# Attention and FFN block on eight cores: LayerNorm of the tokens in another order, and one piece of a ternary cut moved from head 13 to head 14

## The chip, the cores and the metric

The kernel runs as one program on all eight NeuronCores of one Trainium2 chip. No core talks to another: cores 0 to 3 work on the first sequence of the batch, cores 4 to 7 on the second, and each core computes 256 of the 1024 query rows. The metric is the time on the device in microseconds of the slowest of the eight cores. Three runs of the kernel before gave 358.34, 359.16 and 359.54 us, so the median is 359.16 us. Engines are named as in the profile: PE is TensorE, PEld its weight loads, DVE is VectorE, ACT is ScalarE, POOL is GpSimd, SP issues the DMAs.

## The reference

Everything is float32. x is 2 x 1024 x 512, with 16 heads of 128, and a hidden size of 1365.

```python
x = x + _layernorm(attention(_layernorm(x)))     # q, k, v per head; scores * 128**-0.5; causal; softmax; W_O summed over heads
x = x + _layernorm(ffn(_layernorm(x)))           # ffn: silu(x w1q) * (x w3q) @ w2q
# ternary_quant(w): s = mean(|w|); q = clip(round(w / s), -1, 1) * s
```

Layer norms have no weights: (x - mean) / sqrt(var + 1e-5) over the 512 columns. The three weights of the FFN are cut to -1, 0 or 1 times their mean absolute value, and that cut is computed in the kernel too.

## The kernel before, in words

**Splitting of numbers.** PE multiplies in a rounded float32 (fp32r). Each operand is kept as a high part, the rounded value, and a low part, the remainder. ACT writes the high part (a Copy, the helpers that end in `_hi`), DVE or POOL the low part (a subtraction, helpers in `_lo`). A product is three terms: high x high, high x low, low x high.

**The opening.** Each core normalises all 1024 tokens of its sequence, in eight tiles of 128 tokens x 512 columns (`xin`, which shares its memory with the ternary weights and is called `ternary_f` in the trace). For tile n: SP loads it; DVE takes its statistics (`x_statistics`, lines 801 and 804); POOL turns the variance into 1/sqrt(var + eps) in two small instructions (`x_rstd_of`, lines 576 and 579), for as many tiles at once as `VARIANCES` says; then the norm is applied in place, by DVE (`early_norm`, line 808) for the tiles in `VECTOR_NORMS`, or by ACT (`x_norm`, line 663) for those in `SCALAR_NORMS`, which need one more small POOL instruction (`x_shift_of`, line 585). PE transposes the tile by four products with the identity (`x_transpose`, line 1091) into one of five PSUM banks, ACT writes the high part (`x_hi`, line 668) and DVE the low part (`x_lo`, line 823) into `tokens`. Between these PE runs products of nothing (`keep_busy`, line 1077), whose results nobody reads: each is one float32 product of the identity by itself and appears in the trace as two passes.

When tiles 0 to 3 are done PE computes the values of the first pair of heads from them, V(0,0) and V(0,1), 48 products at line 1149. They need the low part of w_v (`first_v_lo`, line 813). Then tiles 4 to 7 are transposed, and the keys K(0,0) of head 0 follow at line 1108. They need the low part of w_k (`first_k_lo`, line 818), and the queries after them need the low parts of all eight tiles. ACT, DVE and POOL each work through their own list in the order it is written, and an instruction that waits holds up all that stand behind it.

**The heads.** The order of PE, DVE and ACT over the 16 heads comes from three lists (`steps`, `vector_steps`, `scalar_steps`). On DVE the step S of a head is the maximum over scores, P the addition that packs two blocks of probabilities (line 949), T the low part of the transposed probabilities (line 955), K, Q and V the low parts of keys, queries and values, and Y, in odd heads, the low part of the products of probabilities and tokens (lines 893 and 895). PE computes Y in four chunks. The first and the fourth share the bank tp0, so PE starts the fourth only when DVE has read the first. POOL computes the low parts of w_k and w_q for a later head (`kq_lo`, line 590).

**The ternary cuts.** The 22 pieces of w1 and w3 are cut during heads 8 to 13 on DVE. `ternary(k)` is a comparison (line 882) and a `scalar_tensor_tensor` (line 884), both on 128 x 512 numbers in SBUF. `CUT_COUNT` gives the pieces of each head and `ROOM` the steps after which they stand: in an odd head up to four after S of block 2 and the rest after T of block 2; in heads 10 and 14 up to four after S of block 2.

## Time and profile before

| | us |
|---|---|
| median of three runs | 359.16 (358.34 to 359.54) |
| the profiled execution | 358.91 |
| span of its slowest core, core 3 | 357.1 |
| spans of the eight cores | 355.6 to 357.1 |
| PE busy on core 3 | 346.1, 97% of the span |
| DVE, ACT, POOL busy | 264.1, 158.5, 93.8 |

The profile is of one execution. Its own time is 358.91 us, and 1.8 us of that lie outside the span of the slowest core, which runs from its first to its last instruction. Start times are counted from the start of each core's span. In a row of the timeline the number in brackets is how long the engine sat idle before the instruction, with what ended the wait.

### The profile page before, as it was taken

To read this page: it belongs to the slowest core of one execution; us is meant where nothing else is said; L and a number is where in the kernel's file an instruction comes from. 1 tells how busy PE (TensorE), PEld (TensorE's weight loads), DVE (VectorE), ACT (ScalarE), POOL (GpSimd) and SP (SyncE) were. 2 spreads that over 40 slices of the span, in tenths; PEclk is the share of its full clock that TensorE was granted. 3 is DMA by queue.
4 is the path that set the end of the run, shared out by engine and by line. 5 is a ranking of instruction groups with operands and counts; after the bars stand their busy time and mean duration, and the time that the engine had idled before them with its cause. 6 is when DMAs were issued, how large, how long until landed. Compare 5 with 4: busy or idle time off the path is not lost.

```text
span 357.1 us, 5275 instructions; the slowest of 8 cores (355.6 to 357.1 us)
## 1 busy us (share of the span) xinstructions
PE 346.1 (97%) x1982; PEld 301.5 (84%) x1982; DVE 264.1 (74%) x563; ACT 158.5 (44%) x333; POOL 93.8 (26%) x83
## 2 busy tenths in 40 slices
PE   6999999999999999999999999999999999999993
PEld 5988989888988898889888898898888878978882
DVE  5964496889772677875879678768797768678993
ACT  1484662456362353663432636443526245333320
POOL 3362841244222042412240412242401201211001
PEclk9899999999999999999999999999999999999999
DMA  7977365121762020222130121220200300820001
GB/s 198 304 228 249 92 209 203 59 71 50 220 226 85 2 71 27 80 62 88 60 90 0 29 61 59 89 88 1 51 39 5 85 0 3 266 89 0 2 0 59
DMA packets 9097, 32.13 MB, mean 90 GB/s; under 512 B 1136, under 2 KB 1264, under 8 KB 8304
## 3 DMA queue, kind: packets, MB, share of 16 engines
q1 hardware_dynamic: 9072, 31.79, 28.7%
q8 instruction: 16, 0.26, 0.3%
q14 instruction: 9, 0.07, 0.1%
HBM read 31.26 MB, written 0.52 MB: 89 GB/s over the span
## 4 chain that ended last, share of the span: by engine, by line
PE 90%; DVE 4%; DMA 1%; POOL 1%; ACT 1%; issue 1%; SPq 0%; POOLq 0%; DVEq 0%
PE accum L1108 12%; PE score L1108 12%; PE accum L1134 9%; PE score L1171 9%; PE accum L1120 6%; PE score L1376 4%; PE tp L1237 4%; PE tp L1189 4%; PE accum L1280 3%; PE tp L1280 3%; PE accum L1402 3%; PE accum L1210 2%; PE tp L1239 2%; PE score L1210 2%; PE accum L1149 2%; PE accum L1249 2%
## 5 line engine op out<-in xcount | busy, mean ns | idle before, releaser
L600 POOL TENSOR_TENSOR w_kqo<-raw_kqo,w_kqo 128x512 fp32r<-128x512 f32 x16 | 20.7, 1295 | 145.3 <-ACT w_kqo L677 145.3
L737 ACT ACTIVATE probs<-score,small 128x512 f32<-128x512 f32 x48 | 32.8, 687 | 55.4 <-DVE small L937 39.4
L1108 PE MATMUL score<-tokens,w_kqo 128*128 128x512 f32 x192 | 47.5, 396 | 0.0
L1108 PE MATMUL accum<-tokens,w_kqo 128*128 128x512 f32 x192 | 46.4, 390 | 0.0
L1108 PEld LDWEIGHTS accum<-tokens,w_kqo 128*128 128x128 f32 x192 | 36.0, 188 | 7.8 <-DVE w_kqo L818 0.2
L1108 PEld LDWEIGHTS score<-tokens,w_kqo 128*128 128x128 f32 x192 | 35.1, 188 | 6.9
L590 POOL TENSOR_TENSOR w_kqo<-raw_kqo,w_kqo 128x1024 fp32r<-128x1024 f32 x14 | 33.9, 2420 | 13.5 <-ACT w_kqo L673 13.5
L1171 PE MATMUL score<-keys,qt 128*128 128x512 f32 x144 | 36.5, 396 | 0.3 <-DVE qt L830 0.2
L1134 PE MATMUL accum<-w_v,tokens 128*128 128x512 f32 x144 | 33.5, 391 | 0.0
L1171 PEld LDWEIGHTS score<-keys,qt 128*128 128x128 f32 x144 | 26.2, 188 | 6.7 <-DVE qt L830 0.7
L1134 PEld LDWEIGHTS accum<-w_v,tokens 128*128 128x128 f32 x144 | 26.8, 188 | 5.5
L955 DVE TENSOR_TENSOR by_rows<-tp,by_rows 128x512 fp32r<-128x512 f32 x32 | 22.0, 688 | 9.7 <-ACT by_rows L743 9.5
L610 POOL TENSOR_TENSOR w_v<-raw_v,w_v 128x1024 fp32r<-128x1024 f32 x7 | 16.8, 2400 | 46.2 <-ACT w_v L684 46.2
L1120 PE MATMUL accum<-tokens,w_kqo 128*128 128x256 f32 x192 | 26.8, 288 | 0.0
L1237 PE MATMUL tp<-by_rows 128*128 128x512 f32 (+1 forms) x88 | 24.7, 342 | 0.7 <-DVE y_rows L895 0.7
L1120 PEld LDWEIGHTS accum<-tokens,w_kqo 128*128 128x128 f32 x192 | 23.8, 189 | 0.4 <-issue 0.4
L833 DVE TENSOR_TENSOR keys<-score,keys 128x512 fp32r<-128x512 f32 x16 | 11.0, 689 | 16.9 <-ACT keys L689 16.9
L743 ACT ACTIVATE by_rows<-tp 128x512 fp32r<-128x512 f32 x32 | 19.1, 599 | 9.1 <-PE tp L1189 8.0
L833 DVE TENSOR_TENSOR values<-accum,values 128x512 fp32r<-128x512 f32 x16 | 10.9, 686 | 14.4 <-ACT values L689 14.4
L872 DVE TENSOR_REDUCE small<-ternary_f 128x1 f32<-128x512 f32 x33 | 20.4, 676 | 0.0
L1239 PE MATMUL tp<-by_rows 128*128 128x256 f32 (+1 forms) x88 | 20.3, 249 | 0.0
L689 ACT ACTIVATE values<-accum 128x512 fp32r<-128x512 f32 x16 | 9.5, 603 | 24.2 <-PE accum L1134 21.7
(163 smaller groups left out, 754.3 us busy)
## 6 DMA issues: line engine op xcount, KB each, us to landing
raw_kqo<-wkqo SPq DMA_DIRECT2D x14, 512.0 KB, 3.6
ternary_f<-w SPq DMA_DIRECT2D x2, 2816.0 KB, 13.3
raw_kqo<-wkqo SPq DMA_DIRECT2D x18, 256.0 KB, 2.7
raw_v<-wv SPq DMA_DIRECT2D x7, 512.0 KB, 3.8
ternary_f<-x SPq DMA_DIRECT2D x8, 256.0 KB, 6.1
ternary_f<-w SPq DMA_DIRECT2D x1, 1536.0 KB, 9.8
tokens_f<-w SPq DMA_DIRECT2D x1, 1536.0 KB, 9.8
ternary_f<-w SPq DMA_DIRECT2D x1, 1280.0 KB, 8.6
```

The lines of the kernel that those rows point to most:

```text
L590: nc.gpsimd.tensor_tensor(w_kqo[:, n % 2, 1, 0:2 * D], raw_kq(n), f32(w_kqo[:, n % 2, 0, 0:2 * D]), ALU.subtract).then_inc(s_kq, 1)
L600: nc.gpsimd.tensor_tensor(w_kqo[:, n % 2, 1, 2 * D:3 * D], raw_kqo[:, 2 * D:3 * D], f32(w_kqo[:, n % 2, 0, 2 * D:3 * D]), ALU.subtract).th ...
L737: nc.scalar.activation(probs[:, PLACES[n]:PLACES[n] + HALF], score[n][:, :], ACT.Exp, bias=negmax[:, t:t + 1], scale=1.0 if n == 1 else -1 ...
L833: nc.vector.tensor_tensor(lo, src, f32(hi), ALU.subtract).then_inc(s_acc_free, 1)
L955: nc.vector.tensor_tensor(lo, t_bank(op[2]), f32(hi), ALU.subtract).then_inc(s_t_free, 1)
L1108: ins = nc.tensor.matmul(bank(op)[:, :], w_kqo[:, head % 2, a, c * E:(c + 1) * E], xnt[:, b, c, half_of(half)], start=(c == 0 and n == 0), ...
L1120: ins = nc.tensor.matmul(dst, w_kqo[:, head % 2, a, D + c * E:D + (c + 1) * E], own[:, b, c, :, 0:OWN], start=(c == 0 and n == 0), stop=(c ...
L1134: ins = nc.tensor.matmul(bank(op).rearrange("p (l e) -> p l e", l=2), xnt[:, a, c, q_tile(part - QUAD)], w_v[:, :, b, c * 2 * E:(c + 1) * ...
L1171: ins = nc.tensor.matmul(score[tile + half][:, :], qt[:, a, q_tile(tile)], kt[:, b, half_of(half)], start=(n == 0), stop=(n == 2))
L1237: nc.tensor.matmul(sums[:, :, first:P], x_rows[:, 0, j, q_tile(c)], p[:, :, q], start=(j == 0), stop=False)
L1239: ins = nc.tensor.matmul(sums[:, 0:2, first:P], x_rows[:, 1, j, q_tile(c)], p[:, 0:2, q], start=False, stop=(j == HK - 1))
L1280: ins = nc.tensor.matmul(bank(op)[:, :], zt[:, h % 2, a, z_tile(t)], w_kqo[:, (h + 1) % 2, b, 2 * D:3 * D], start=(n == 0), stop=(n == 2))
```

## The change

Five things change. The statistics of tiles 0 and 1 are no longer taken together, and on DVE the norm of tile 0 stands ahead of the statistics of tile 2, and the norms of tiles 1 and 2 ahead of those of tile 3. POOL takes the variances of tiles 4 and 5 together, and of 6 and 7. Tile 7 is normalised by ACT. The products of nothing stand in four stretches of 10, 2, 1 and 6 ahead of the first four transposes, instead of 13 and 5 ahead of tiles 0 and 2. One ternary piece goes from head 13 to head 14. On ACT and DVE some splits of weights and of V(0,0) change places with those of the tiles.

```diff
--- before.py
+++ after.py
@@ -45,7 +45,7 @@
 TERMS = ((0, 0), (0, 1), (1, 0))
 XBANKS = 5
 
-WARM_UP, BETWEEN = 13, 5
+AWAIT = 10, 2, 1, 6
 LAST = HEADS - 1
 
 
@@ -59,9 +59,9 @@
 EARLY = (("V", 0, 0), ("V", 0, 1), ("K", 0, 0), ("Q", 0, 0), ("K", 0, 1))
 
 
-VECTOR_NORMS, SCALAR_NORMS = (0, 1, 2, 3, 6, 7), (4, 5)
-
-VARIANCES = ((0, 1), (1, 1), (2, 1), (3, 1), (4, 1), (5, 1), (6, 1), (7, 1))
+VECTOR_NORMS, SCALAR_NORMS = (0, 1, 2, 3, 6), (4, 5, 7)
+
+VARIANCES = ((0, 1), (1, 1), (2, 1), (3, 1), (4, 2), (6, 2))
 
 
 ABS_ORDER = [MC + m for m in range(MC)] + [2 * MC + m for m in range(MC)] + list(range(MC))
@@ -73,7 +73,7 @@
 
 QUAD = 2
 
-CUT_COUNT = {8: 8, 9: 1, 10: 2, 11: 1, 12: 8, 13: 2}
+CUT_COUNT = {8: 8, 9: 1, 10: 2, 11: 1, 12: 8, 13: 1, 14: 1}
 
 
 def values_in(h):
@@ -705,21 +705,21 @@
 
             x_hi(0)
             x_hi(1)
+            x_hi(2)
             first_v_hi(0)
             first_v_hi(1)
-            x_hi(2)
             x_hi(3)
+            first_kq_hi(0)
             x_norm(4)
             x_norm(5)
-            first_kq_hi(0)
+            result_hi(("V", 0, 0))
+            x_norm(7)
             x_hi(4)
-            x_hi(5)
             first_kq_hi(1)
-            x_hi(6)
-            x_hi(7)
-            result_hi(("V", 0, 0))
+            for n in range(5, KT):
+                x_hi(n)
+            kq_hi(1)
             result_hi(("V", 0, 1))
-            kq_hi(1)
             result_hi(("K", 0, 0))
             v_hi(1)
             result_hi(("Q", 0, 0))
@@ -899,28 +899,27 @@
             dve.wait_ge(s_blank, 1)
             for g in range(1, HK):
                 nc.vector.memset(mask_low[g * OWN:(g + 1) * OWN, 0:g * P], MASKED).then_inc(s_blank, 1)
-            x_statistics(0, 2)
+            x_statistics(0, 1)
+            x_statistics(1, 1)
+            early_norm(0)
             x_statistics(2, 1)
-            early_norm(0)
             early_norm(1)
+            x_lo(0)
+            early_norm(2)
             x_statistics(3, 1)
-            x_lo(0)
             x_lo(1)
-            early_norm(2)
+            x_lo(2)
             early_norm(3)
             first_v_lo(0)
             first_v_lo(1)
-            x_lo(2)
             x_statistics(4, 2)
             x_lo(3)
-            x_statistics(6, 1)
-            x_statistics(7, 1)
+            x_statistics(6, 2)
             early_norm(6)
-            early_norm(7)
+            result_lo(("V", 0, 0))
             first_k_lo()
             for n in range(4, KT):
                 x_lo(n)
-            result_lo(("V", 0, 0))
             result_lo(("V", 0, 1))
             result_lo(("K", 0, 0))
             result_lo(("Q", 0, 0))
@@ -1292,12 +1291,9 @@
                     ins.then_inc(s_x1t, 1)
 
 
-            keep_busy(WARM_UP)
-            x_transpose(0)
-            x_transpose(1)
-            keep_busy(BETWEEN)
-            x_transpose(2)
-            x_transpose(3)
+            for n in range(4):
+                keep_busy(AWAIT[n])
+                x_transpose(n)
             values(("V", 0, 0))
             values(("V", 0, 1))
             for n in range(4, KT):
```

In the rows below `ternary_f` is `xin`, BN_STATS and BN_AGGR are `x_statistics`, TENSOR_SCALAR at line 808 is a norm, `tokens` at line 823 an `x_lo`, `w_v` at line 813 a `first_v_lo`.

DVE in the opening, from the statistics of tile 2 on, before:

```order
L801 BN_STATS small<-ternary_f 128x6
L804 BN_AGGR small<-small 128x2
L808 TENSOR_SCALAR ternary_f<-ternary_f,small 128x512 x2
L801 BN_STATS small<-ternary_f 128x6
L804 BN_AGGR small<-small 128x2
L823 TENSOR_TENSOR tokens<-tp,tokens 128x4x128 x2
L808 TENSOR_SCALAR ternary_f<-ternary_f,small 128x512 x2
L813 TENSOR_TENSOR w_v<-raw_v,w_v 128x512 x2
L823 TENSOR_TENSOR tokens<-score,tokens 128x4x128
```

and after, from the norm of tile 0 on:

```order
L808 TENSOR_SCALAR ternary_f<-ternary_f,small 128x512
L801 BN_STATS small<-ternary_f 128x6
L804 BN_AGGR small<-small 128x2
L808 TENSOR_SCALAR ternary_f<-ternary_f,small 128x512
L823 TENSOR_TENSOR tokens<-tp,tokens 128x4x128
L808 TENSOR_SCALAR ternary_f<-ternary_f,small 128x512
L801 BN_STATS small<-ternary_f 128x6
L804 BN_AGGR small<-small 128x2
L823 TENSOR_TENSOR tokens<-tp,tokens 128x4x128
L823 TENSOR_TENSOR tokens<-score,tokens 128x4x128
L808 TENSOR_SCALAR ternary_f<-ternary_f,small 128x512
L813 TENSOR_TENSOR w_v<-raw_v,w_v 128x512 x2
```

The norm of tile 0 now stands ahead of the statistics of tile 2. Behind these stand one norm and an `x_lo` where there were two norms. The `x_lo` of tile 2 has moved ahead of `first_v_lo`.

PE in the opening, before (line 1077 is a product of nothing, line 1091 a transpose, line 1149 the first values):

```order
L1077 MATMUL accum<-identity 128x128 x13
L1091 MATMUL tp<-identity,ternary_f 128x128 x8
L1077 MATMUL accum<-identity 128x128 x5
L1091 MATMUL score<-identity,ternary_f 128x128 x8
L1149 MATMUL accum<-w_v,tokens 128x256 x48
```

and after:

```order
L1076 MATMUL accum<-identity 128x128 x10
L1090 MATMUL tp<-identity,ternary_f 128x128 x4
L1076 MATMUL accum<-identity 128x128 x2
L1090 MATMUL tp<-identity,ternary_f 128x128 x4
L1076 MATMUL accum<-identity 128x128
L1090 MATMUL score<-identity,ternary_f 128x128 x4
L1076 MATMUL accum<-identity 128x128 x6
L1090 MATMUL score<-identity,ternary_f 128x128 x4
L1148 MATMUL accum<-w_v,tokens 128x256 x48
```

Eighteen products of nothing have become nineteen, and they stand between the tiles. From this place on a line of PE's code has a number one lower than before.

DVE at the end of head 13 (from the last small work on block 2 of the probabilities to the first chunk of Y), before:

```order
L961 TENSOR_TENSOR small<-small 128x1
L963 RECIPROCAL small<-small 128x1
L882 TENSOR_SCALAR is_less<-ternary_f,small 128x512
L884 SCALAR_TENSOR_TENSOR ternary<-ternary_f,small,is_less 128x512
L833 TENSOR_TENSOR keys<-score,keys 128x512
L893 TENSOR_TENSOR rest<-tp,y_rows 128x256
L895 TENSOR_TENSOR y_rows<-tp,rest 128x2x128
```

and after:

```order
L960 TENSOR_TENSOR small<-small 128x1
L962 RECIPROCAL small<-small 128x1
L833 TENSOR_TENSOR keys<-score,keys 128x512
L893 TENSOR_TENSOR rest<-tp,y_rows 128x256
L895 TENSOR_TENSOR y_rows<-tp,rest 128x2x128
```

The two instructions of the piece no longer stand ahead of the low part of the keys and of Y. In head 14 they stand, after, between the maximum over block 2 of the scores and P:

```order
L940 TENSOR_REDUCE small<-score 128x1
L944 ISA score,small<-score,mask,small 128x512
L944 ISA small 128x1
L882 TENSOR_SCALAR is_less<-ternary_f,small 128x512
L884 SCALAR_TENSOR_TENSOR ternary<-ternary_f,small,is_less 128x512
L948 TENSOR_TENSOR probs<-probs 128x384
L833 TENSOR_TENSOR keys<-accum,keys 128x512
```

Before, line 949 followed the two instructions of line 945 directly.

## Rows read from the trace of the kernel before

**Rows 1.** The page, busy time of each engine, core 3.
```profile
PE 346.1 (97%) x1982; PEld 301.5 (84%) x1982; DVE 264.1 (74%) x563; ACT 158.5 (44%) x333; POOL 93.8 (26%) x83
```

**Rows 2.** Spans and clocks of the cores.
```profile
core 3: 357.1 us, clock 0.994
...
core 6: 357.0 us, clock 0.999
```

**Rows 3.** Timeline, start of K(0,0), core 3, then core 6: start, duration, engine, line.
```profile
21.43 3.06 PE L1108 MATMUL accum<-tokens,w_kqo 128*128 128x512 f32 x12
...
21.07 3.01 PE L1108 MATMUL accum<-tokens,w_kqo 128*128 128x512 f32 x12
```

**Rows 4.** Timeline, end of head 13, core 3.
```profile
276.59 2.68 POOL L590 TENSOR_TENSOR w_kqo<-raw_kqo,w_kqo 128x1024 fp32r<-128x1024 f32 x1 [0.95 <-ACT w_kqo L673]
...
277.06 2.76 DVE L884 SCALAR_TENSOR_TENSOR ternary<-ternary_f,small,is_less 128x512 fp32r<-128x512 f32 x1
...
277.37 0.60 ACT L689 ACTIVATE keys<-score 128x512 fp32r<-128x512 f32 x1 [0.86 <-PE score L1108]
...
281.26 0.50 PE L1237 MATMUL tp<-by_rows 128*128 128x512 f32 x1 [0.74 <-DVE y_rows L895]
...
282.38 0.48 PE L1210 MATMUL score<-by_rows,values 128*128 128x512 f32 x1
```

**Rows 5.** Timeline, the same two steps in head 11, core 3.
```profile
235.15 0.60 ACT L689 ACTIVATE keys<-score 128x512 fp32r<-128x512 f32 x1 [0.89 <-PE score L1108]
...
239.23 0.48 PE L1210 MATMUL score<-by_rows,values 128*128 128x512 f32 x1
```

**Rows 6.** Timeline, P in heads 13 and 14, and POOL in between, core 3.
```profile
271.97 0.56 DVE L949 TENSOR_TENSOR probs<-probs 128x384 f32<-128x384 f32 x1 [0.39 <-ACT probs L737]
...
291.39 0.56 DVE L949 TENSOR_TENSOR probs<-probs 128x384 f32<-128x384 f32 x1 [1.52 <-ACT probs L737]
...
300.79 1.28 POOL L600 TENSOR_TENSOR w_kqo<-raw_kqo,w_kqo 128x512 fp32r<-128x512 f32 x1 [21.52 <-ACT w_kqo L677]
```

**Rows 7.** Timeline, the opening from tile 2 to the first values, core 6.
```profile
7.23 0.69 DVE L801 BATCH_NORM_STATS2 small<-ternary_f 128x6 f32<-128x512 f32 x1 [2.08 <-DMA ternary_f<-x]
...
8.06 0.97 DVE L808 TENSOR_SCALAR ternary_f<-ternary_f,small 128x512 f32<-128x512 f32 x2
...
8.73 0.72 POOL L579 TENSOR_TENSOR small<-small 128x1 f32<-128x1 f32 x1
...
9.95 1.29 DVE L823 TENSOR_TENSOR tokens<-tp,tokens 128x512 fp32r<-128x512 f32 x2
10.24 0.57 POOL L579 TENSOR_TENSOR small<-small 128x1 f32<-128x1 f32 x1
...
11.16 0.99 DVE L808 TENSOR_SCALAR ternary_f<-ternary_f,small 128x512 f32<-128x512 f32 x2
...
12.06 1.28 DVE L813 TENSOR_TENSOR w_v<-raw_v,w_v 128x512 fp32r<-128x512 f32 x2
...
12.89 5.99 PE L1149 MATMUL accum<-w_v,tokens 128*128 128x256 f32 x48
```

**Rows 8.** Timeline: transposes of tile 7, core 6; ACT's norm of tile 4, core 3.
```profile
20.47 0.66 PE L1091 MATMUL score<-identity,ternary_f 128*128 128x128 f32 x4 [0.27 <-DVE ternary_f L808]
...
16.95 0.82 ACT L663 ACTIVATE ternary_f<-ternary_f,small 128x512 f32<-128x512 f32 x1 [3.06 <-POOL small L585]
```

**Rows 9.** Timeline: three rows of core 3, then the five products of core 6.
```profile
6.89 0.69 DVE L801 BATCH_NORM_STATS2 small<-ternary_f 128x6 f32<-128x512 f32 x1 [1.92 <-DMA ternary_f<-x]
...
10.03 2.11 PE L1077 MATMUL accum<-identity 128*128 128x128 f32 x10
...
13.26 5.98 PE L1149 MATMUL accum<-w_v,tokens 128*128 128x256 f32 x48
...
9.58 1.28 PE L1077 MATMUL accum<-identity 128*128 128x128 f32 x10
```

**Rows 10.** Windows, core 3: stretch, length, busy time of PE, PEld, DVE, ACT, POOL, clock, DMA.
```profile
8.40:9.00 0.60, 0.60 (x4) 0.60 (x5) 0.60 (x2) 0.00 (x0) 0.60 (x1) 0.50 1.09 314
```

## The prediction

> **What bounds the kernel now.** I read the page first: PE is busy for 97% of the span [rows 1], so a change pays only where PE waits, and where another engine works without PE waiting it is free. Then I read the spans of the cores [rows 2] beside the start of K(0,0), the first keys [rows 3]. Core 3 starts them at 21.43 us and ends at 357.1, core 6 at 21.07 and 357.0: 335.67 and 335.93 us from there to the end. So the whole rest runs at one length on each core, nothing in it waits for an absolute time, and the time is the start of K(0,0) on the latest core, plus 335.7 to 335.9 us, minus whatever goes out of the heads. The change touches these two things and no other. Last I read the timeline where PE sits idle: the end of head 13, and the opening.
>
> **The piece that leaves head 13.** After the small work on block 2, DVE starts the second instruction of the piece at 277.06 and holds it for 2.76 us, over the POOL subtraction that runs from 276.59 to 279.27 [rows 4]. Behind it stand the low part of the keys and that of the first chunk of Y. PE can start the fourth chunk of Y only when the first has been read, and sits idle for 0.74 us, until 281.26 [rows 4]. The true delay is read against head 11, which has the same steps, the same POOL subtraction and no piece at this place. From ACT's high part of the keys to the start of the product of values, head 11 needs 239.23 - 235.15 = 4.08 us [rows 5], head 13 282.38 - 277.37 = 5.01 us [rows 4]. The piece costs 0.93 us of PE's path. The ends for its removal are 0.74 (the idle time alone) and 0.93; I take 0.93, since head 11 is what head 13 becomes.
>
> The Trainium skill (SBUF — State Buffer, section "SBUF: two separate sides") says that VectorE and GpSimd share a pair of ports under an exclusive lock, which a VectorE instruction with two SBUF inputs and a GpSimd instruction that reads SBUF hold against each other to the end. The 2.76 us agree. By that rule the stall could come back wherever the piece goes; that is weighed next, from rows.
>
> **The piece that enters head 14.** There it stands ahead of P. In head 13 a piece already stands at that place and DVE still waits 0.39 us for ACT's exponentials before P; in head 14, with none, it waits 1.52 us [rows 6]. So the piece takes 1.13 us and fits in the wait, with 0.39 to spare. POOL starts nothing between 279.27 [rows 4] and 300.79 [rows 6], so there is nothing to collide with at 290 us. Cost 0. Were that cover gone, P and behind it the transposes of block 1 would come later by what exceeds 1.52 us.
>
> **The opening, up to V(0,0).** All cores wait for the DMA of tile 2: DVE takes its statistics at 7.23 us on core 6 after 2.08 us idle [rows 7], at 6.89 on core 3 after 1.92 [rows 9]. The norm of tile 0, the first statistics taken singly and the first ten products of nothing all move into that idle stretch, so they save work behind it and not time ahead of it. The DMA order is not touched. From the DMA on I add DVE's list, with steps from core 6 [rows 7]: statistics of a tile with their aggregate 8.06 - 7.23 = 0.83; a norm (12.06 - 11.16) / 2 = 0.45; a low part (11.16 - 9.95) / 2 = 0.61.
> Before: 0.83 + 2 x 0.45 + 0.83 + 2 x 0.61 + 2 x 0.45 = 4.68, and 0.15 of waiting make the 4.83 from 7.23 to 12.06.
> After: 0.83 + 0.45 + 0.61 + 0.45 + 0.83 + 2 x 0.61 + 0.45 = 4.84. One norm went ahead of the DMA, and the low part of tile 2 came in. Added to it is a new wait: the norm of tile 2 needs POOL's second instruction, which starts at 8.73 and takes between 0.57 and 0.72 us [rows 7], so it is there at 9.30 to 9.45, while DVE arrives at 7.23 + 0.83 + 0.45 + 0.61 = 9.12. I take 9.30, since only one norm now runs beside POOL. Behind the waiting norm stand everything else of DVE's and PE's tile 2. So the split of w_v starts 5.02 us after the DMA instead of 4.83, 0.19 later. V(0,0) waits for it and for the transposes of tile 3. Before, PE had eight transposes after the last norms and started V(0,0) at 12.89, 0.83 after the start of the split [rows 7]; now four of them remain and the split itself (0.64, and a few hundredths to be seen) is level with them, about 0.72. V(0,0) starts 0.05 to 0.1 later than before; I take 0.07.
>
> **From V(0,0) to K(0,0).** PE waits 0.27 us for DVE's norm of tile 7 before it transposes that tile [rows 8]. Afterwards ACT makes this norm, in 0.82 us [rows 8], after those of tiles 4 and 5 and one split. On core 6, DVE starts the split of w_v at 12.25 (1.21 for two halves), then two statistics (at most 1.66), one low part (0.61) and two statistics (1.66), to 17.39; POOL's instructions for the pair take at most twice 0.72, to 18.83, and ACT's norm ends at 19.65. PE wants the tile at 20.47 - 0.27 + 0.07 = 20.27. So it is ready 0.6 us early even by these upper values, and DVE's norm of tile 6 and the split of w_k (0.45 and 0.61 behind POOL, with the split of V(0,0) between them, 0.61) end at 20.5, level with PE's last transpose. So the 0.27 goes. What could be late next are the four transposes of each tile themselves, which are PE's own work. The splits that moved on ACT (V(0,0), V(0,1), w_kq of head 1) keep the tiles' high parts in time: Q(0,0) needs all low parts 3 us after K(0,0), and they end some 0.5 to 0.9 us ahead. SP's loads behind the split of w_v move by 0.2 and land microseconds before use. K(0,0) starts 0.27 - 0.07 = 0.20 earlier for a given arrival of tile 2. Ends: 0.0 and 0.35.
>
> **The core that ran at the lower clock.** Core 3 had tile 2 at 6.89, 0.34 earlier than core 6, but its V(0,0) came at 13.26: 6.37 us after the DMA against core 6's 12.89 - 7.23 = 5.66 [rows 7, 9]. Its granted clock was 0.50 from about 8.3 to 11.8 us [rows 10], the level of 1.2 GHz, after PE had sat idle, and its ten passes of nothing took 2.11 us against 1.28 [rows 9]. Only one core had it in this stretch, and it was the slowest. Without it the slowest core is core 6. This costs 21.43 - 21.07 = 0.36 us, and whether it happens is chance in both kernels. I count half of it, 0.18, as going, because PE's idle stretches before tile 1 are shorter now.
>
> **Sum.** 358.91 (the profiled execution) - 0.93 - 0.20 - 0.18 = 357.60. The median of the three runs is 0.25 above the profiled execution; a median of new runs should lie as much above, which gives 357.85. I take 357.8. Two figures move together here: 358.08 is 0.3% below 359.16, and 0.3%, 1.08 us, is about what a measurement of this kernel can tell from no change. The forecast lies close to that line.
>
> **The rivals.**
> A. Both parts work: 357.8, own range 357.3 to 358.3. Chance 0.62.
> B. The opening gives nothing: the wait for POOL and the low part of tile 2 eat the 0.27, or ACT's longer list delays a tile. For it speaks that DVE's list behind the DMA got longer (4.84 against 4.68). Against it, that the 0.27 is PE's own wait. Only head 13 is left: 359.16 - 0.93 = 358.2, up to 358.7 with a tile late by 0.5. Chance 0.23.
> C. Head 13's stall does not leave the path: DVE is free earlier, but PE is held at the next hand-over (the fourth chunk, or the weighing of Y). For it speaks only that DVE was busy through nearly all of that stretch; against it head 11 and head 13's own numbers. Then 359.16 - 0.2 = 358.9. Chance 0.07.
> D. Slower: the six products of nothing between tiles 2 and 3 are run at the lower clock on the slowest core. At 0.211 us a pass (2.11 / 10 [rows 9]) twelve passes take 2.5 us instead of 1.5, so the transposes of tile 3 and V(0,0) come about 1 us late where before a cold stretch cost 0.7; if the clock rises only after V(0,0) has begun, 48 products of 0.125 us (5.98 / 48 [rows 9]) run at half rate for part of the 6 us, another 1 to 2 us. It decides from the point where the granted clock is 0.50 at the start of tile 2's transposes. 358.91 - 0.93 + 1.0 + 1.5 = 360.5. Against it: one core of eight showed the low level, and before tile 1. Chance 0.06.
> The Trainium skill (TensorE: Matmul & The Clock Gate, Part 1) says that the throttled level is the default and activity releases it, and that the same kernel can see it at different points from run to run. One core of eight here agrees. By that rule thinner activity between tiles 0 and 3 would make D more frequent.
> The last 0.02 is an opening that gains more than 0.35.
>
> **How the numbers follow.** Range 357.1 to 358.9: A whole, B whole, C's value; left out are D and the tails. Faster than 358.08: three quarters and more of A, a fifth of B, the last 0.02, together 0.56. Within 0.3%: the rest of A and B, and C, 0.38. Slower: D, 0.06.
>
> **What would show it.** Right: the piece's second instruction never takes over 1 us; PE has no wait of 0.7 us near 280 us; from the keys' high part to the product of values head 13 needs 4.1 us; DVE still waits about 0.4 before P in head 14; K(0,0) starts 7.9 us after V(0,0) instead of 8.18; V(0,0) starts 5.7 us after tile 2's statistics on a core at full clock; 335.7 to 335.9 becomes 334.8 to 335.0. Wrong: a norm of tile 2 that waits well over 0.2 us; a tile of 4 to 7 for which PE waits; several cores with a clock of 0.50 between 7 and 14 us; a new wait of PE in heads 13 or 14.

## The result, and the profile after

The changed kernel takes 357.81 us (median of 6 runs), the kernel before 359.05 in as many runs on the same chip. In some runs, here and below, two or more cores had a mean granted clock of only 0.81 to 0.93; ratios and the medians given from here on leave these runs out, and of such a trace only the other cores are read. So taken the medians are 357.47 (four runs, 357.00 to 357.87) and 358.94 (five runs). The ratio is 0.9958, with a 95% interval of 0.9946 to 0.9970: about 1.5 us faster, 1.1 to 1.9. A second set of five runs of the changed kernel gave 0.9949 [0.9935, 0.9964]. The profiled execution took 357.74.

The page has nearly the same busy times as before [rows 1], and the median spans of the dies went from 356.3 and 356.2 us to 354.4 and 354.7. Page and spans after, beside [rows 2]:

```profile
PE 345.9 (97%) x1984; PEld 302.4 (85%) x1984; DVE 262.1 (74%) x562; ACT 159.0 (45%) x334; POOL 92.7 (26%) x80
...
core 3: 356.0 us, clock 0.994
```

Core 3 is again the slowest, and again it is the one whose clock was low in the opening. The other seven end at 354.2 to 354.8.

Where the time went is read with four landmarks on each core: the statistics of tile 2 (DVE, 128x6), the start of V(0,0), of K(0,0), and of K(0,1), the first `score<-tokens,w_kqo 128x512`. From V(0,0) on they differ by a few hundredths between cores. The first row of the table holds for cores on which DVE stood ready when tile 2 landed; on cores 1 and 4 before, tile 2 came so early (5.58 and 5.90 us) that DVE was still busy with tiles 0 and 1, and V(0,0) started 6.25 and 6.08 after its statistics:

| us | before | after | forecast |
|---|---|---|---|
| statistics of tile 2 to V(0,0), full clock | 5.66 | 5.93 | 5.73 |
| the same, core 3 | 6.37 | 6.41 | – |
| V(0,0) to K(0,0) | 8.18 | 7.49 | 7.9 |
| K(0,0) to K(0,1) | 4.60 | 4.27 | not in the sum |
| K(0,1) to the end, mean of 8 cores | 331.15 | 330.34 | 0.93 less |

The opening gave 0.75 us (core 6, from tile 2 to K(0,1): 18.44 to 17.69), the rest 0.81 by the mean of the cores (0.91 on core 3, 331.10 to 330.19). Timeline after, the end of head 13 on core 3 (start, duration, engine, line, operation), then the piece and P in head 14:

```profile
276.37 2.39 POOL L590 TENSOR_TENSOR w_kqo<-raw_kqo,w_kqo 128x1024 fp32r<-128x1024 f32 x1 [0.94 <-ACT w_kqo L673]
277.16 0.60 ACT L689 ACTIVATE keys<-score 128x512 fp32r<-128x512 f32 x1 [0.88 <-PE score L1107]
277.80 0.69 DVE L833 TENSOR_TENSOR keys<-score,keys 128x512 fp32r<-128x512 f32 x1 [1.38 <-ACT keys L689]
...
280.15 0.48 PE L1236 MATMUL tp<-by_rows 128*128 128x512 f32 x1
...
281.25 0.48 PE L1209 MATMUL score<-by_rows,values 128*128 128x512 f32 x1
...
288.60 0.48 DVE L882 TENSOR_SCALAR is_less<-ternary_f,small 128x512 f32<-128x512 f32 x1
289.12 0.75 DVE L884 SCALAR_TENSOR_TENSOR ternary<-ternary_f,small,is_less 128x512 fp32r<-128x512 f32 x1
...
290.26 0.56 DVE L948 TENSOR_TENSOR probs<-probs 128x384 f32<-128x384 f32 x1 [0.39 <-ACT probs L737]
```

A point on where the pieces stand, since the text ahead of the prediction has it otherwise: in an odd head one piece stands after S of block 2 and the next after T of block 2, and in heads 10 and 14 one after S of block 2 (the 4 in `ROOM` counts other work of DVE, the sums of absolute values). So the piece that left head 13 was the one after T.

Against [rows 4]: DVE idles 1.38 us and takes the keys' low part at once, PE starts the fourth chunk of Y with no wait in its row, and from the keys' high part to the product of values head 13 takes 281.25 - 277.16 = 4.09 us instead of 5.01. In head 14 the piece's second instruction takes 0.75 instead of 2.76, and DVE still waits 0.39 for ACT before P, exactly as in head 13 before [rows 6].

The opening of core 6 after, to be laid beside [rows 7] and [rows 8]:

```profile
6.50 0.69 DVE L801 BATCH_NORM_STATS2 small<-ternary_f 128x6 f32<-128x512 f32 x1 [0.23 <-DMA ternary_f<-x]
...
8.62 0.55 DVE L808 TENSOR_SCALAR ternary_f<-ternary_f,small 128x512 f32<-128x512 f32 x1 [0.17 <-POOL small L579]
...
11.15 0.54 DVE L808 TENSOR_SCALAR ternary_f<-ternary_f,small 128x512 f32<-128x512 f32 x1
11.60 1.29 DVE L813 TENSOR_TENSOR w_v<-raw_v,w_v 128x512 fp32r<-128x512 f32 x2
...
12.43 5.99 PE L1148 MATMUL accum<-w_v,tokens 128*128 128x256 f32 x48
...
17.58 0.55 DVE L808 TENSOR_SCALAR ternary_f<-ternary_f,small 128x512 f32<-128x512 f32 x1 [1.30 <-POOL small L579]
...
18.04 0.68 DVE L833 TENSOR_TENSOR values<-accum,values 128x512 fp32r<-128x512 f32 x1
18.64 0.68 DVE L818 TENSOR_TENSOR w_kqo<-raw_kqo,w_kqo 128x512 fp32r<-128x512 f32 x1
18.70 1.04 PE L1090 MATMUL tp<-identity,ternary_f 128*128 128x128 f32 x8
...
19.57 0.60 PE L1090 MATMUL score<-identity,ternary_f 128*128 128x128 f32 x4
19.93 2.99 PE L1107 MATMUL accum<-tokens,w_kqo 128*128 128x512 f32 x12
...
22.75 1.60 PE L1119 MATMUL accum<-tokens,w_kqo 128*128 128x256 f32 x12
...
24.19 1.09 PE L1107 MATMUL score<-tokens,w_kqo 128*128 128x512 f32 x4
```

V(0,0) starts 5.93 us after the statistics. The transposes of tile 7 (19.57) follow those of tiles 5 and 6 (18.70) without a wait, K(0,0) follows 0.36 later, and Q(0,0) (L1119) 2.82 after that. The same stretch of the kernel before, core 6:

```profile
18.86 0.55 DVE L808 TENSOR_SCALAR ternary_f<-ternary_f,small 128x512 f32<-128x512 f32 x1 [1.31 <-POOL small L579]
19.11 0.73 POOL L579 TENSOR_TENSOR small<-small 128x1 f32<-128x1 f32 x1
19.16 1.04 PE L1091 MATMUL tp<-identity,ternary_f 128*128 128x128 f32 x8
19.87 0.55 DVE L808 TENSOR_SCALAR ternary_f<-ternary_f,small 128x512 f32<-128x512 f32 x1 [0.46 <-POOL small L579]
20.33 0.69 DVE L818 TENSOR_TENSOR w_kqo<-raw_kqo,w_kqo 128x512 fp32r<-128x512 f32 x1
...
21.07 2.59 PEld L1108 LDWEIGHTS accum<-tokens,w_kqo 128*128 128x128 f32 x12 [0.18 <-DVE w_kqo L818]
...
23.33 1.28 DVE L833 TENSOR_TENSOR values<-accum,values 128x512 fp32r<-128x512 f32 x2
24.15 1.68 PE L1120 MATMUL accum<-tokens,w_kqo 128*128 128x256 f32 x12
```

Three delays stand here. From the transposes of tiles 5 and 6 to those of tile 7 it was 20.47 [rows 8] - 19.16 = 1.31 us, now 0.87: 0.44. From those to K(0,0) it was 0.60, now 0.36: 0.24, since K(0,0)'s weights waited for the low part of w_k. From K(0,0) to Q(0,0) it was 3.08, now 2.82: 0.26, behind the low part of V(0,0), which came at 23.33; the next experiments test that.

### The profile page after: what moved, and what is told of

Same layout as the page of the kernel before. It is cut to its first block, busy times and chain, and to the rows that moved or that the text cites. A ratio compares the mean times of both kernels' runs of the same rounds, so it can differ in the third digit from the quotient of the medians.

```text
span 356.0 us, 5280 instructions; the slowest of 8 cores (354.2 to 356.0 us)
## 1 busy us (share of the span) xinstructions
PE 345.9 (97%) x1984; PEld 302.4 (85%) x1984; DVE 262.1 (74%) x562; ACT 159.0 (45%) x334; POOL 92.7 (26%) x80
## 4 chain that ended last, share of the span: by engine, by line
PE 94%; DMA 2%; DVE 2%; issue 1%; ACT 0%; POOL 0%; SPq 0%; POOLq 0%; DVEq 0%
PE score L1107 12%; PE accum L1107 12%; PE accum L1133 9%; PE score L1170 9%; PE accum L1119 6%; PE tp L1236 4%; PE score L1372 4%; PE tp L1188 4%; PE accum L1279 3%; PE accum L1148 3%; PE tp L1279 3%; PE accum L1398 3%; PE tp L1238 2%; PE accum L1209 2%; PE score L1209 2%; DMA ternary_f<-x 2%
## 5 line engine op out<-in xcount | busy, mean ns | idle before, releaser
L1119 PE MATMUL accum<-tokens,w_kqo 128*128 128x256 f32 x192 | 26.7, 288 | 0.0
L1119 PEld LDWEIGHTS accum<-tokens,w_kqo 128*128 128x128 f32 x192 | 23.9, 189 | 0.1
```

The lines of the kernel that those rows point to most:

```text
L1119: ins = nc.tensor.matmul(dst, w_kqo[:, head % 2, a, D + c * E:D + (c + 1) * E], own[:, b, c, :, 0:OWN], start=(c == 0 and n == 0), stop=(c ...
```

## The experiments

The landmarks, for cores at full clock in the opening unless said. Where no ratio is given, a kernel is read from one profiled execution:

| kernel | tile 2 to V(0,0) | V to K(0,0) | K(0,0) to K(0,1) | K(0,1) to end (mean) |
|---|---|---|---|---|
| piece alone | 5.67 | 8.18 | 4.60 | 330.26 |
| opening alone | 5.93 | 7.49 | 4.27 | 331.21 |
| low part of V(0,0) late | 5.93 | 7.49 | 4.77 | 330.40 |
| tile 7 by DVE | 5.93 | 7.49 | 4.28 | 330.26 |
| variances singly | 5.93 | 8.57 | 4.56 | 330.31 |
| POOL writes only | 5.67 | 8.18 | 4.60 | 330.26 |
| piece in head 11 | 5.93 | 7.49 | 4.28 | 331.29 |
| two stretches, new order | 6.16 | 8.97 or 7.49 | 4.28 | 330.31 |
| four stretches, old order | 7.30 (core 6); 8.06 to 10.16 with slow passes | 7.50 | 4.64 | 331.16 |
| lean list | 5.24 (two cores; 5.55 to 6.31 on four) | 7.66 | 4.56 | 330.44 |
| lean list, w_kq early | 5.25 | 7.66 | 4.27 | 330.25 |

### The two halves of the change

The piece alone, in the kernel before:

```diff
-CUT_COUNT = {8: 8, 9: 1, 10: 2, 11: 1, 12: 8, 13: 2}
+CUT_COUNT = {8: 8, 9: 1, 10: 2, 11: 1, 12: 8, 13: 1, 14: 1}
```

> The kernel before with the one ternary piece moved from head 13 to head 14, the opening unchanged. Theory (two separate parts): the time falls by 0.93 us (ratio 0.9974), PE's wait of 0.74 us near 281 us is gone, from the start of the second keys K(0,1) to the end a core needs 331.1 to 331.3 minus 0.93 = 330.2 to 330.4 us, and V(0,0) to K(0,0) stays 8.18 us. Rival (the opening is what pays, and head 13's wait is hidden again later): ratio 0.999 to 1.000 and 331 us from K(0,1) to the end.

Measured: ratio 0.9967 [0.9954, 0.9981], median 358.10. The stretch from K(0,1) to the end fell from 331.15 to 330.26, the opening stayed.

The opening alone is the changed kernel with the old table:

```diff
-CUT_COUNT = {8: 8, 9: 1, 10: 2, 11: 1, 12: 8, 13: 1, 14: 1}
+CUT_COUNT = {8: 8, 9: 1, 10: 2, 11: 1, 12: 8, 13: 2}
```

> The changed kernel with the ternary piece put back in head 13, so the opening alone. Theory: per core at full clock, 17.7 us from tile 2's statistics to K(0,1) instead of 18.4, so 0.7 us less (ratio 0.998), and PE's wait of 0.74 us in head 13 is back. The recorded forecast for this part was only 0.20 us (ratio 0.9994). The arrival of tile 2's DMA moves by some tenths from run to run, so the trace from that arrival on decides between the two.

Measured: ratio 0.9978 [0.9961, 0.9995], median 358.26. The opening has the changed kernel's numbers, PE's wait of 0.73 us in head 13 is back, and the rest takes 331.21. The two parts add up within their intervals: 0.33% and 0.22%, against 0.42% for both.

### What the opening's gain hangs on

DVE's low part of V(0,0) goes back behind the low parts of tiles 4 to 7:

```diff
             early_norm(6)
-            result_lo(("V", 0, 0))
             first_k_lo()
             for n in range(4, KT):
                 x_lo(n)
+            result_lo(("V", 0, 0))
```

> The changed kernel with DVE's low part of V(0,0) put back behind the low parts of all tiles. Theory: Q(0,0) writes into the bank that V(0,0) was in, so PE waits for this low part: from K(0,0) to K(0,1) it takes 4.57 us as before instead of 4.27, 0.3 us more. K(0,0) itself is unchanged (7.49 us after V(0,0)) since what waits is behind it. Rival (Q waits for the low part of tile 7, or for POOL's low part of w_q): 4.27 us stays, since both come earlier here, not later.

Timeline, core 3:

```profile
20.38 2.99 PE L1107 MATMUL accum<-tokens,w_kqo 128*128 128x512 f32 x12
22.81 1.30 DVE L833 TENSOR_TENSOR values<-accum,values 128x512 fp32r<-128x512 f32 x2
23.63 1.56 PE L1119 MATMUL accum<-tokens,w_kqo 128*128 128x256 f32 x11 [0.27 <-DVE values L833]
```

K(0,0) comes as before, but Q(0,0) starts 3.25 us after it instead of 2.82, and the row names the instruction it waits for. K(0,1) is 0.50 late. Q(0,0) accumulates in the PSUM bank from which V(0,0) has to be read first; the move of this one low part is what gained the third delay. The price was larger than the 0.33 between the kernels, since here the low part comes 22.81 - 20.38 = 2.43 us after the start of K(0,0), and in the kernel before 23.33 - 21.07 = 2.26.

Tile 7's norm back on DVE, the pairs of variances kept:

```diff
-VECTOR_NORMS, SCALAR_NORMS = (0, 1, 2, 3, 6), (4, 5, 7)
+VECTOR_NORMS, SCALAR_NORMS = (0, 1, 2, 3, 6, 7), (4, 5)
...
-            x_norm(7)
...
             early_norm(6)
+            early_norm(7)
```

> The changed kernel with the norm of tile 7 on DVE again, behind that of tile 6, POOL's pairs kept. Theory (what took PE's wait for tile 7 away is POOL's pairing and the earlier statistics, not ScalarE): V(0,0) to K(0,0) stays within 0.1 us of 7.49; DVE's low part of w_k comes 0.45 us later and just reaches K(0,0) in time. Rival (ScalarE's norm is the cause): PE waits again ahead of tile 7's transposes, 0.4 us, and K(0,0) starts 7.9 us after V(0,0) or later.

No landmark moved. PE's wait for tile 7 is gone whichever engine makes the norm.

The variances singly, everything else as changed:

```diff
-VARIANCES = ((0, 1), (1, 1), (2, 1), (3, 1), (4, 2), (6, 2))
+VARIANCES = ((0, 1), (1, 1), (2, 1), (3, 1), (4, 1), (5, 1), (6, 1), (7, 1))
```

> The changed kernel with POOL taking the variances of tiles 4 to 7 one by one. Theory (the pairing is what makes tile 7 come in time): POOL needs 0.3 + 0.6 us for each of four tiles and 0.3 us for three shifts in a row, about 0.9 us longer to tile 7's shift, so ACT's norm of tile 7 ends about 0.9 us later, 0.4 us after PE wants it, and K(0,0) starts 7.8 to 8.0 us after V(0,0). Rival (DVE's order alone is the cause): 7.49 us stays.

Timeline, core 3:

```profile
18.91 0.68 DVE L818 TENSOR_TENSOR w_kqo<-raw_kqo,w_kqo 128x512 fp32r<-128x512 f32 x1
18.92 0.80 POOL L585 TENSOR_SCALAR small<-small 128x1 f32<-128x1 f32 x1
19.75 0.81 ACT L663 ACTIVATE ternary_f<-ternary_f,small 128x512 f32<-128x512 f32 x1 [1.57 <-POOL small L585]
...
20.62 0.66 PE L1090 MATMUL score<-identity,ternary_f 128*128 128x128 f32 x4 [0.85 <-ACT ternary_f L663]
```

PE waits 0.85 us for ACT's norm, and ACT waited 1.57 for POOL. V(0,0) to K(0,0) takes 8.57: 1.08 more than changed and 0.4 more than before, which is beyond the 7.8 to 8.0 I had expected. About half of it is not the number of instructions: POOL's last one for tile 7 (L585) took 0.80 us, on all eight cores, where those of tiles 4 and 5 took 0.27. It started 0.01 us behind DVE's split of w_k, which ran for 0.68. Without these 0.53 us K(0,0) would come about 8.0 after V(0,0), an estimate from these rows: still 0.55 later than with the pairs. With the 0.3 that follows up to K(0,1), the single variances cost 1.4 us here, the meeting of the two instructions included. So the pairs matter and the engine of tile 7, given the pairs, does not: POOL was the last in the chain to PE. In the kernel before DVE's norm of tile 6 starts at 18.86 after 1.31 idle behind POOL, 5.97 us after V(0,0); with the pairs 17.58, 5.15 after it.

### Why the piece costs where it stands

In the kernel before, POOL's last subtraction of this kind, the one of head 13, becomes a write of zeros (the low part of two matrices of head 15 is left out of the result), so that POOL no longer reads SBUF:

```diff
+                if n == LAST:
+                    nc.gpsimd.memset(f32(w_kqo[:, n % 2, 1, 0:2 * D]), 0.0).then_inc(s_kq, 1)
+                    return
```

> The kernel before, in which POOL writes zeros into the low part of head 15's w_k and w_q instead of the difference, so that it reads nothing from SBUF at that place; the output is not the reference's. The piece still stands in head 13 on DVE. Theory (collision): the second instruction of the piece takes 0.75 us as elsewhere instead of 2.76, PE's wait of 0.74 us in head 13 is gone, and from K(0,1) to the end it takes 330.2 to 330.4 us. Rival (DVE has too much work in head 13, whatever POOL does): DVE is 1.2 us later than in head 11 in any case and PE waits as before.

Timeline, core 3:

```profile
276.82 1.24 DVE L885 TENSOR_SCALAR is_less<-ternary_f,small 128x512 f32<-128x512 f32 x1
276.83 0.95 POOL L591 MEMSET w_kqo<- 128x1024 f32 x1 [0.92 <-ACT w_kqo L676]
278.10 0.76 DVE L887 SCALAR_TENSOR_TENSOR ternary<-ternary_f,small,is_less 128x512 fp32r<-128x512 f32 x1
```

The second instruction takes 0.76 instead of 2.76, PE's wait is gone, and the stretch to the end is as short as with the piece moved. So the price was POOL's subtraction under it, and not the piece's own work. Whether it is that POOL reads, or only that its instruction is long, this run leaves open: the second instruction starts at 278.10, when the write of zeros had ended at 277.78. What I had not expected is the first one: the comparison took 1.24 us, where it takes 0.48 in head 14 of the changed kernel, and ended 0.28 after the write. It has one SBUF input, and POOL's write has none. In the kernel before it was POOL that took longer:

```profile
276.56 0.47 DVE L882 TENSOR_SCALAR is_less<-ternary_f,small 128x512 f32<-128x512 f32 x1
```

That comparison started 0.03 us ahead of POOL's subtraction [rows 4] and took its usual 0.47, and the subtraction took 2.68 where it takes 2.39 without a piece at this place. The Trainium skill (SBUF — State Buffer, section "SBUF: two separate sides") says that a VectorE instruction in a two-port mode and any GpSimd instruction exclude each other. Both rows agree with that rule, if the comparison runs in such a mode; for that speaks that alone it takes 0.48 us where the two-input instruction of the same size takes 0.75. That it does is not shown. Which engine gets in first can't be read from the starts either: the comparison is ahead by 0.03 us in one kernel and by 0.01 in the other, and is held only in the second.

The second test puts the piece at the same step of another odd head, in the changed kernel:

```diff
-CUT_COUNT = {8: 8, 9: 1, 10: 2, 11: 1, 12: 8, 13: 1, 14: 1}
+CUT_COUNT = {8: 8, 9: 1, 10: 2, 11: 2, 12: 8, 13: 1}
```

> The changed kernel with the piece behind T of head 11 instead of head 14. Theory (collision with POOL's subtraction of w_k and w_q, which stands at the same place in each odd head): DVE's second instruction takes 2.7 us there, PE waits 0.74 us near 238 us, and from K(0,1) to the end a core needs 331.1 to 331.3 us as before the change. Rival (head 13 was special, because its neighbours are crowded): no wait in head 11 and 330.2 to 330.4 us.

Timeline of its slowest core, head 11:

```profile
233.48 2.70 POOL L590 TENSOR_TENSOR w_kqo<-raw_kqo,w_kqo 128x1024 fp32r<-128x1024 f32 x1 [0.97 <-ACT w_kqo L673]
...
233.96 2.77 DVE L884 SCALAR_TENSOR_TENSOR ternary<-ternary_f,small,is_less 128x512 fp32r<-128x512 f32 x1
...
238.17 0.50 PE L1236 MATMUL tp<-by_rows 128*128 128x512 f32 x1 [0.73 <-DVE y_rows L895]
```

The wait moved with it, with its length, and the stretch from K(0,1) is 331.29 again. With the run above, the whole 0.9 us belongs to the meeting of the two instructions.

### The products of nothing

Two stretches in the new order, 18 products in all instead of 19:

```diff
-AWAIT = 10, 2, 1, 6
+AWAIT = 13, 0, 5, 0
```

> The changed kernel with the products of nothing in two stretches, 13 ahead of tile 0 and 5 ahead of tile 2, as before. Theory (the stretches only matter for the clock): on a core with the clock at 1.0 throughout, nothing changes: 5.92 us from tile 2's statistics to V(0,0), 17.7 to K(0,1), within 0.05. On a core that falls to 0.50, V(0,0) comes 0.3 to 0.7 later. Rival (the six products ahead of tile 3 or the thirteen ahead of tile 0 stand in PE's way): a difference of 0.1 us or more on the cores at full clock.

Timeline of core 1, the first row of V(0,0) on core 2, and a window of core 1 (stretch, length, busy time of PE, PEld, DVE, ACT, POOL, granted clock, DMA):

```profile
8.41 1.28 PE L1076 MATMUL accum<-identity 128*128 128x128 f32 x10
...
11.99 0.65 PE L1090 MATMUL score<-identity,ternary_f 128*128 128x128 f32 x4 [1.87 <-DVE ternary_f L808]
12.68 7.47 PE L1148 MATMUL accum<-w_v,tokens 128*128 128x256 f32 x48
...
12.41 6.00 PE L1148 MATMUL accum<-w_v,tokens 128*128 128x256 f32 x48
...
14.00:15.00 1.00, 1.00 (x7) 1.00 (x7) 1.00 (x4) 0.00 (x0) 0.23 (x1) 0.50 0.89 231
```

Two things came that I had not expected in this size. The ten passes stand ahead of the transposes of tile 2 and make V(0,0) 0.23 later on all cores. And PE then idles 1.87 us ahead of tile 3; on four of the six cores that can be read the granted clock is 0.50 (1.2 GHz) for a part of the values, and their 48 products take 7.47 us instead of 5.99. In the changed kernel six products of nothing fill that gap.

The four stretches in the old order:

```diff
-WARM_UP, BETWEEN = 13, 5
+AWAIT = 10, 2, 1, 6
...
-            keep_busy(WARM_UP)
-            x_transpose(0)
-            x_transpose(1)
-            keep_busy(BETWEEN)
-            x_transpose(2)
-            x_transpose(3)
+            for n in range(4):
+                keep_busy(AWAIT[n])
+                x_transpose(n)
```

> The kernel before with only the products of nothing spread as in the changed kernel: 10, 2, 1, 6 ahead of tiles 0 to 3. Theory (the stretches serve the clock, and by themselves move nothing on a core at full clock): 18.44 us from tile 2's statistics to K(0,1) stays within 0.1, V(0,0) at 5.66 to 5.8. In the opening of before 7 of 24 profiled cores fell to the lower clock; if the spread is what guards the clock, at most one of eight here. Rival (the order of the tiles guards it, the spread does not): two or three of eight.

I had this wrong. It took 362.56 us in the profiled execution, and V(0,0) starts 8.06 to 8.28 us after the statistics on five cores. Timeline of core 1, the slowest, and a window of it:

```profile
13.36 1.12 PE L1091 MATMUL score<-identity,ternary_f 128*128 128x128 f32 x4 [1.44 <-DVE ternary_f L808]
14.26 2.77 PE L1077 MATMUL accum<-identity 128*128 128x128 f32 x12
...
14.00:15.00 1.00, 1.00 (x7) 1.00 (x6) 0.96 (x2) 0.49 (x1) 0.00 (x0) 1.00 0.90 299
```

In the old order the norms of tiles 2 and 3 come one behind the other, so there is no gap between their transposes, and the twelve passes (1.5 us at full clock, 2.77 here) push tile 3 and V(0,0) back. On core 6, whose passes behind tile 0 all ran at full speed, V(0,0) starts 7.30 us after the statistics, 1.64 later than before, and 1.50 of that are the passes. The others had slow passes as well, in the second stretch four in 1.06 us instead of 0.61 on six of them. The stretches and the order of the norms are one change.

### A shorter list on DVE

Since V(0,0) had become later, the statistics of tile 3 go ahead of the norm that waits for POOL, the low part of tile 2 behind the split of w_v, and ACT splits w_v before the high part of tile 2:

```diff
-AWAIT = 10, 2, 1, 6
+AWAIT = 10, 2, 4, 1
...
-            x_hi(2)
             first_v_hi(0)
             first_v_hi(1)
+            x_hi(2)
...
-            early_norm(2)
             x_statistics(3, 1)
+            early_norm(2)
             x_lo(1)
-            x_lo(2)
             early_norm(3)
...
+            x_lo(2)
```

> The changed kernel with DVE's list behind tile 2's DMA made leaner: the statistics of tile 3 go ahead of the norm of tile 2 (so that it need not wait for POOL), the low part of tile 2 behind the splits of w_v, ACT's splits of w_v ahead of tile 2's high part, stretches 10, 2, 4, 1. Theory: the split of w_v starts 0.83 + 0.45 + 0.61 + 0.83 + 0.45 + 0.61 + 0.45 = 4.23 us after tile 2's statistics instead of 5.09, V(0,0) at 5.06 instead of 5.92; then 0.1 to 0.2 of the 0.86 is lost, since the norms of tiles 6 and 7 and the split of w_k come only 0.25 earlier and had 0.5 to spare. 0.65 to 0.75 us faster than the changed kernel, ratio to the kernel before 0.9938. Rival (V(0,0) is then held by the DMA of w_v or by ACT's high parts): the same time as the changed kernel, ratio 0.9958.

V(0,0) starts 5.24 us after the statistics of tile 2 where w_v and tile 3 had landed in time (cores 3 and 4 of the six that can be read), 0.69 earlier than in the changed kernel. On cores 2, 6 and 7 w_v or tile 3 landed later, and on core 5 DVE waited 0.56 us for ACT's high part of tile 0; they needed 5.55 to 6.31. V to K takes 0.17 more, and Q(0,0) starts 0.10 us after the low part of tile 7 ends (core 3). It took 357.11 and 357.18. A second version has ACT split w_q of head 0 directly behind its w_k, and DVE the low part of w_k ahead of that of V(0,0):

```diff
             first_kq_hi(0)
+            first_kq_hi(1)
...
-            x_hi(4)
-            first_kq_hi(1)
-            for n in range(5, KT):
+            for n in range(4, KT):
...
             early_norm(6)
-            result_lo(("V", 0, 0))
             first_k_lo()
+            result_lo(("V", 0, 0))
```

> The leaner list of the run before, and ACT's second split of w_k and w_q moved ahead of the norms of tiles 4, 5 and 7 (there ACT idles for about 3 us), with DVE's low part of w_k ahead of that of V(0,0), so that it takes the shared port before POOL's low part of w_q does. Theory: K(0,0) to K(0,1) falls from 4.56 to 4.27 us again, because the low part of tile 7 comes 0.5 us earlier; on cores where the DMA of w_v is in time 17.2 us from tile 2's statistics to K(0,1), against 17.69 of the changed kernel: ratio to the changed kernel 0.9985. Rival (POOL gets the port first): DVE's low part of w_k stalls for up to 1.3 us and K(0,0) starts 8.2 us or more after V(0,0). Second rival: w_v's DMA holds V(0,0) on most cores, and the time is that of the changed kernel.

Timeline, core 5:

```profile
7.34 0.70 DVE L800 BATCH_NORM_STATS2 small<-ternary_f 128x6 f32<-128x512 f32 x1 [1.31 <-DMA ternary_f<-x]
...
18.79 0.68 DVE L817 TENSOR_TENSOR w_kqo<-raw_kqo,w_kqo 128x512 fp32r<-128x512 f32 x1
...
18.89 1.73 POOL L595 TENSOR_TENSOR w_kqo<-raw_kqo,w_kqo 128x512 fp32r<-128x512 f32 x1
```

From tile 2 to K(0,1) it takes 17.17 to 17.25 us on all eight cores (before 18.44, changed 17.69). Ratio 0.9928 [0.9909, 0.9946], times from 356.48 to 357.20. The changed kernel again, on the same chip:

> The changed kernel as it is, beside the version above on the same chip. Expected 0.9958 of the kernel before (0.9946 to 0.997 measured), in the trace 17.69 us from tile 2's statistics to K(0,1) on cores at full clock, 7.49 us from V(0,0) to K(0,0), 4.27 us to K(0,1). If one core in eight runs its opening at the lower clock that core has 18.2.

It gave 0.9949 [0.9935, 0.9964], 357.26 to 358.10. The second version is faster than before; that it is faster than the changed kernel rests on the 0.51 us of the landmarks, since the two intervals overlap.

## Why the prediction was right or wrong

**The piece leaving head 13 (0.93): right.** Of 0.74 and 0.93 the larger was the true one: 4.09 us from the keys' high part to the product of values, and 0.89 less to the end by the mean of cores with the piece alone. The idle time in a row undercounts, as PE's ends are modelled; the same step in a head without the piece gave the delay.

**The piece entering head 14 (0): right.** Nothing of POOL lay over it, and the 0.39 us of DVE's wait before P was left.

**V(0,0) later by 0.07: mis-sized.** It was 0.27. The list to the split of w_v came out at 5.10 instead of 5.02: the norm of tile 2 starts 2.12 us after the statistics (forecast 2.07) and the other instructions came out hundredths longer. The larger part is the last step, which I set at 0.72 because only four transposes were left. It stayed at 0.83 (12.43 - 11.60). In both kernels the last norm, tile 3's, is what V(0,0) waits for: its end is 11.69 after, 12.15 before [rows 7], and V(0,0) starts 0.74 later in both. Fewer transposes behind it save nothing when the others had been running beside the norm.

**V(0,0) to K(0,0) shorter by 0.27: mis-sized.** It was 0.68. I took the wait in the row; start to start it was 0.44. The other 0.24 is K(0,0)'s wait for the low part of w_k. I had seen that split "level with PE's last transpose" in the new order, but had not asked what it cost in the old one. The cause that I named for the gain, ACT's norm of tile 7, is wrong as well: with DVE making it nothing changes; with the variances taken singly all of it goes and more, and by the estimate above most of it even without the longer POOL instruction. The bound that I worked out for tile 7 counted on the pairs, but I put the gain down to the engine. Two kernels that would part the pairs from DVE's new order were not tried: the pairs in the old order, and the new order with single variances and DVE's norm of tile 7. How the 0.68 divides between the two stays open.

**Q(0,0) (cost 0): a term was left out.** I asked only whether the low parts of the tiles were in time. The low part of V(0,0) holds the PSUM bank of Q(0,0), and its move ahead gave 0.33 us to K(0,1). So 334.8 to 335.0 from K(0,0) to the end became 334.5 to 334.7.

**The opening in all:** forecast 0.20, own ends 0.0 and 0.35; it was 0.75, outside them. I had given such a gain a chance of 0.02. Two missed gains of 0.41 and 0.33 stand against one missed loss of 0.20 (with rounding).

**The core at the lower clock (0.18, half of 0.36): not delivered in this execution.** Core 3 was cold again; its twelve passes took 2.60 us instead of 1.50:

```profile
7.64 0.70 DVE L801 BATCH_NORM_STATS2 small<-ternary_f 128x6 f32<-128x512 f32 x1 [1.75 <-DMA ternary_f<-x]
...
11.26 2.60 PE L1076 MATMUL accum<-identity 128*128 128x128 f32 x12
...
11.00:12.00 1.00, 1.00 (x7) 1.00 (x6) 0.69 (x2) 0.50 (x2) 0.72 (x2) 0.50 1.02 342
```

It cost 6.41 - 5.93 = 0.48 us here and 0.71 before. Slow passes behind the statistics of tile 2 show on 7 of 24 cores in three profiled executions with the old opening and on 4 of 56 in seven with the new one. That points to them being rarer, on few executions. Rival D's point was reached on core 3: the clock is 0.50 over tile 2's transposes and the twelve passes. Its price was not: 0.48 us for the first part where I had 1.0, and the 48 values took 5.99 us, at full speed. They ran slow only with the gap ahead of tile 3 left open, for 1.48 us, inside the 1 to 2 that the second part was given.

**The sum came out near for reasons that partly cancel.** For the profiled execution it said 357.60, and that took 357.74. The 0.25 added for the median was luck at best: the median of all six runs lies 0.07 above the profiled execution, but the 357.47 given with the result lies 0.27 below it. On core 3, before against after: tile 2 landed 0.75 later (6.89 and 7.64), from there to K(0,1) it took 0.94 less (19.11 and 18.17), the rest 0.91 less, which makes the 1.1 us of the spans. The moment at which tile 2 lands, 5.4 to 7.9 us over all cores and executions, I had carried as fixed; on the slowest core it weighs as much as a term of the sum. So an opening 0.55 too small in the forecast stood against a late transfer and a cold core that it did not count. Rival B (head 13 alone, 358.2) is what the piece alone measured, 358.10, and the opening came on top of that. Rival C fell: head 13's stall left the path whole.

## What to carry to other kernels

When a wait is to be priced, measure start to start around it, against the same steps where the wait is absent, and not the idle time in its row. When an instruction is moved ahead, list every buffer that it frees as well as the data that it makes: here one low part gave 0.3 to 0.5 us because it held a PSUM bank. And find which engine is last in the chain behind a norm before changing who does the norm: the two small POOL instructions for each tile were the limit, and the engine that made the norm was not.

## What the runs showed of the hardware

- POOL's two small instructions take 0.23 + 0.71 = 0.94 us for two columns (from 14.47 us on core 6 after), and 0.22 + 0.57 = 0.79 for one (from 16.63 before), 1.58 for two tiles.
- Beside a write of zeros by POOL, which reads nothing, DVE's comparison took 1.24 us instead of 0.48. In the other direction POOL's subtraction took 1.73 us behind a DVE subtraction that had started 0.10 before it, against 1.30 in the changed kernel, and a POOL instruction on one column took 0.80 instead of 0.27 behind DVE's split of w_k, which had started 0.01 before it.
- The granted clock of a window and the speed of the passes can differ: at 14 us in the old order with four stretches the window has 1.00 while a pass of nothing takes 2.77 / 12 = 0.231 us instead of 0.125. The duration of a known pass is the surer sign.
- Where PE had sat idle for 1.87 us ahead of tile 3, the clock was low during a part of the values on four cores and not on two, in one execution.
